# Expert results added to the output rows unit by unit, without a combine stage

### What does this kernel compute?

```python
# x: (4, 2048, 256), tokens after attention; N = 8192, E = 8, F = 1024, capacity 1280
x = x + _L0_ffn_ref(_layernorm(x, axis=-1), gate_w, wi_gate, wi_up, wo)
# inside, for each of the two choices k of a token:
valid = pos < capacity
disp = jnp.zeros((E, capacity, D)).at[eid, pos_c].add(jnp.where(valid[:, None], x_flat, 0.0))
gate = silu(einsum('ecd,efd->ecf', disp, wi_gate))
up = einsum('ecd,efd->ecf', disp, wi_up)
expert_out = einsum('ecf,edf->ecd', gate * up, wo)
out = out + jnp.where(valid[:, None], ew[:, None] * expert_out[eid, pos_c], 0.0)
```

### What was edited?

There is no combine stage, and no `x1rows` or `yrows`. Routing writes the tokens after attention straight to `out`, and writes each row's two slot weights to a small DRAM table, `wflat`. In the expert stage GpSimd gathers, for each unit, the slot weights (`w_slot`) and the output rows as they stand (`old`). VectorE computes `ysb = yp * w_slot + old` for the unit before, in the third gate column of a unit (`PUT_AT = 2`), and GpSimd scatters `ysb` to `out`. The gather of `old` for a unit waits until the scatter of the unit before has landed. ScalarE no longer copies `yp`. The weights of a unit are loaded by SyncE's queue with a row number read into a register, and no longer by GpSimd's indirect DMA. The zeroing of `yrows` in the attention stage is gone.

```diff
@@ -512,8 +510,6 @@
                         load_v(q + 1, 1 - par)
                     kind = "last" if todo is LISTS["last"] else "first" if todo is LISTS["first"] else "middle"
                     rows(par, NC - 1, number(q, use_of(kind, "M", NC - 1)) + 1)
-                    sp.dma_start(yrows[0:B * S * 2].rearrange("(p g r) d -> g p (r d)", p=P, g=4 * NQ)[ds(q * 4, 4)]
-                                 .rearrange("g p x -> p g x"), zeros[:].unsqueeze(1).to_broadcast([P, 4, ZC])).then_inc(y_zeroed, 16)
                     if kind != "last":
                         for g in range(NC - 1):
                             rows(1 - par, g, number(q, use_of(kind, "M", g)) + 1)
...
                 sp.wait_ge(gw_zeroed, 1)
                 sp.dma_start(gw[:, :, 0:E], gate_w).then_inc(gw_loaded, 16)
                 for b in range(B):
-                    sp.dma_start(x1rows[b], X[:, b]).then_inc(x1_out, 16)
+                    sp.dma_start(out[b], X[:, b]).then_inc(x1_out, 16)
                 for b in range(B):
                     sp.wait_ge(xn_done, b * J + J)
-                    sp.dma_start(xrows.rearrange("(p b j) d -> p b j d", b=B, j=J)[:, b],
+                    sp.dma_start(xrows.rearrange("(b p j) d -> p b j d", b=B, j=J)[:, b],
                                  xn[:, b]).then_inc(rows_out, 16)
                 sp.wait_ge(x1_out, 16 * B)
                 for i, src in enumerate((wi_gate, wi_up, wo)):
                     sp.dma_start(raw[:, i], src[0].rearrange("p k f -> p (k f)")).then_inc(w0_in, 16)
+                sp.wait_ge(weighed, 1)
+                sp.dma_start(wflat.rearrange("(b p j k) o -> p b (j k o)", b=B, p=P, j=J),
+                             by_row.rearrange("p (b j) k -> p b (j k)", b=B)).then_inc(weights_out, 16)
                 sp.wait_ge(rows_out, 16 * B)
                 sp.wait_ge(w0_in, 16 * PIECES)
+                sp.wait_ge(weights_out, 16)
 
...
                                allow_small_or_imprecise_dtypes=True).then_inc(consts, 1)
                 nc.gpsimd.iota(tile_no[:], pattern=[[1, TILES]], base=0, channel_multiplier=0,
                                allow_small_or_imprecise_dtypes=True).then_inc(consts, 1)
-                nc.gpsimd.iota(row_no[:], pattern=[[1, C64]], base=-HALF, channel_multiplier=C64,
-                               allow_small_or_imprecise_dtypes=True).then_inc(consts, 1)
-                nc.gpsimd.iota(spare[:], pattern=[[P, TILES]], base=2 * B * S, channel_multiplier=1,
+                nc.gpsimd.iota(row_no[:], pattern=[[S, B], [1, J]], base=-HALF, channel_multiplier=J,
                                allow_small_or_imprecise_dtypes=True).then_inc(consts, 1)
                 nc.gpsimd.iota(unit_no[:], pattern=[[1, UNITS]], base=0, channel_multiplier=0,
                                allow_small_or_imprecise_dtypes=True).then_inc(consts, 1)
...
-                then(v.tensor_tensor(W[:], W[:], valid[:], ALU.mult))
+                v.tensor_tensor(by_row.rearrange("p c k -> p k c"), W[:], valid[:], ALU.mult).then_inc(weighed, 1)
...
                 then(v.tensor_copy(rowof[:, 0:TILES], tabr[:]))
+                then(v.tensor_scalar(used[:], used[:], -float(OUTSIDE), float(OUTSIDE), ALU.mult, ALU.add))
+                then(v.tensor_tensor(tabd[:], tabr[:], used[:], ALU.add))
+                then(v.tensor_copy(dest[:, 0:TILES], tabd[:]))
                 then(v.scalar_tensor_tensor(out=tabd[:], in0=tabr[:], scalar=2.0, in1=second[:], op0=ALU.mult, op1=ALU.add))
-                then(v.tensor_tensor(tabd[:], tabd[:], spare[:], ALU.subtract))
-                then(v.tensor_tensor(tabd[:], tabd[:], used[:], ALU.mult))
-                then(v.tensor_tensor(tabd[:], tabd[:], spare[:], ALU.add))
-                then(v.tensor_copy(dest[:, 0:TILES], tabd[:]))
-
...
+    outrows = out.rearrange("b p j d -> (b p j) d")
+    PUT_AT = 2
...
-        pieces = {"raw": 2 * PIECES * KD * F, "xg": 2 * UT * D, "act_g": 2 * UNIT, "prod": 2 * UNIT, "ysb": 2 * UT * D}
+        pieces = {"raw": 2 * PIECES * KD * F, "xg": 2 * UT * D, "act_g": 2 * UNIT, "prod": 2 * UNIT, "ysb": 2 * UT * D, "old": 2 * UT * D}
+        old = at["old"].rearrange("p (a t d) -> p a t d", a=2, t=UT)
+        w_slot = sb("w_slot", [P, 2, UT, 8], F32)
...
         with nc.Block() as block:
+            @block.sync
+            def _(sp):
+                for n in range(1, UNITS):
+                    row = sp.value_load(wrow[0:1, n:n + 1], min_val=0, max_val=(E - 1) * P)
+                    if n >= 2:
+                        sp.wait_ge(w_lo_done, (n - 1) * NSL)
+                    for i, src in enumerate((wi_gate, wi_up, wo)):
+                        sp.dma_start(raw[:, n % 2, i], src.rearrange("e p k f -> (e p) (k f)")[ds(row, P)]).then_inc(w_in[n % 2][i], 16)
+
             @block.gpsimd
             def _(pool):
-                def gather_w(n):
-                    if n >= 2:
-                        pool.wait_ge(w_lo_done, (n - 1) * NSL).then_inc(passed, 1)
-                    for i, src in enumerate((wi_gate, wi_up, wo)):
-                        nc.gpsimd.indirect_dma_start(
-                            out=raw[:, n % 2, i], out_offset=None, in_=src.rearrange("e p k f -> (e p) (k f)"),
-                            in_offset=bass.IndirectOffsetOnAxis(ap=wrow[:, n:n + 1].bitcast(U32), axis=0),
-                        ).then_inc(w_in[n % 2][i], 16)
-
                 def gather_x(n):
                     if n >= 2:
                         pool.wait_ge(x_turned, n - 1).then_inc(passed, 1)
@@ -1236,22 +1237,50 @@
                             in_offset=bass.IndirectOffsetOnAxis(ap=rowof[:, n * UT + t:n * UT + t + 1].bitcast(U32), axis=0),
                         ).then_inc(x_in[n % 2], 16)
 
+                def gather_w_slot(n):
+                    if n >= 2:
+                        pool.wait_ge(y_put, (n - 1) * UT).then_inc(passed, 1)
+                    for t in range(UT):
+                        at = n * UT + t
+                        nc.gpsimd.indirect_dma_start(
+                            out=w_slot[:, n % 2, t, 0:1], out_offset=None, in_=wflat,
+                            in_offset=bass.IndirectOffsetOnAxis(ap=wsel[:, at:at + 1].bitcast(U32), axis=0),
+                            bounds_check=2 * B * S - 1, oob_is_err=False).then_inc(w_slot_in[n % 2], 16)
+
+                def gather_old(n):
+                    if n >= 2:
+                        pool.wait_ge(y_put, (n - 1) * UT).then_inc(passed, 1)
+                    if n >= 1:
+                        pool.wait_ge(y_out[(n - 1) % 2], 16 * UT * ((n + 1) // 2)).then_inc(passed, 1)
+                    for t in range(UT):
+                        at = n * UT + t
+                        nc.gpsimd.indirect_dma_start(
+                            out=old[:, n % 2, t], out_offset=None, in_=outrows,
+                            in_offset=bass.IndirectOffsetOnAxis(ap=dest[:, at:at + 1].bitcast(U32), axis=0),
+                            bounds_check=B * S - 1, oob_is_err=False).then_inc(old_in[n % 2], 16)
+
                 def scatter(n):
                     pool.wait_ge(y_put, (n + 1) * UT).then_inc(passed, 1)
                     for t in range(UT):
+                        at = n * UT + t
                         nc.gpsimd.indirect_dma_start(
-                            out=yrows, in_=ysb[:, n % 2, t], in_offset=None,
-                            out_offset=bass.IndirectOffsetOnAxis(ap=dest[:, n * UT + t:n * UT + t + 1].bitcast(U32), axis=0),
-                        ).then_inc(y_out[n % 2], 16)
+                            out=outrows, in_=ysb[:, n % 2, t], in_offset=None,
+                            out_offset=bass.IndirectOffsetOnAxis(ap=dest[:, at:at + 1].bitcast(U32), axis=0),
+                            bounds_check=B * S - 1, oob_is_err=False).then_inc(y_out[n % 2], 16)
+                nc.gpsimd.memset(w_slot[:], 0.0).then_inc(w_cleared, 1)
+                nc.gpsimd.memset(old[:], 0.0).then_inc(w_cleared, 1)
+                pool.wait_ge(w_cleared, 2).then_inc(passed, 1)
+                gather_w_slot(0)
                 gather_x(0)
-                gather_w(1)
                 gather_x(1)
                 for n in range(UNITS):
                     if n:
                         scatter(n - 1)
                     if n + 2 < UNITS:
                         gather_x(n + 2)
-                        gather_w(n + 2)
+                    gather_old(n)
+                    if n + 1 < UNITS:
+                        gather_w_slot(n + 1)
                 scatter(UNITS - 1)
                 for i in range(2):
                     pool.wait_ge(y_out[i], 16 * UT * ((UNITS + 1 - i) // 2))
@@ -1274,11 +1303,6 @@
                     act.wait_ge(prod_ready, n * FT + f + 1)
                     at_least(act, y_ready, n * UT)
                     nc.scalar.copy(h_hi[:, f], prod[:, f % 2]).then_inc(h_hi_done, 1)
-
-                def put(n, t):
-                    act.wait_ge(y_ready, n * UT + t + 1)
```

(123 more changed lines are left out.)

### What did one profiled run look like?

One profiled execution on the slowest core, in us unless ns is written; L12 is line 12 of the kernel. 1 busy time (PEld: TensorE's weight loads), 2 busy tenths in 40 slices (PEclk: granted clock), 3 DMA queues, 4 the chain that ended last, 5 costly groups with the idle time before them and its releaser, 6 DMA issues. The chain is left out here.

```text
span 3460.5 us, 64873 instructions
## 1 busy us (share of the span) xinstructions
PE 3088.0 (89%) x23334; PEld 2094.1 (61%) x23334; DVE 2700.1 (78%) x4607; ACT 2323.9 (67%) x5151; POOL 800.5 (23%) x856
## 2 busy tenths in 40 slices
PE   6875999999999999999998558999999999999980
PEld 4443344434434443344343238999999999999980
DVE  5436788898888888888885588888888888888856
ACT  2330777777778777777877457777777777777750
POOL 0001011111111111111111003444444444444420
PEclk9995899999999999999999858999999999999995
DMA  7762122111112221111120414655555555555539
GB/s 255 216 222 66 45 63 63 58 54 55 39 45 63 63 63 50 60 43 47 51 63 14 170 61 171 212 212 212 204 204 206 207 211 212 211 214 208 204 111 388
DMA packets 116998, 459.74 MB, mean 133 GB/s; under 512 B 22609, under 2 KB 24657, under 8 KB 83921
## 3 DMA queue, kind: packets, MB, share of 16 engines
q0 software_dynamic: 43872, 257.46, 20.8%
q1 hardware_dynamic: 69936, 188.81, 16.6%
q10 hardware_dynamic: 2880, 9.44, 0.7%
HBM read 343.68 MB, written 110.89 MB: 131 GB/s over the span
## 5 line engine op out<-in xcount | busy, mean ns | idle before, releaser
L609 ACT ACTIVATE probs<-scores 128x512 f32<-128x512 f32 (+3 forms) x2560 | 1226.9, 531 | 425.3 <-PE scores L754 376.7
L625 DVE TENSOR_REDUCE maxima<-fill 128x2 f32<-128x1024 f32 x768 | 909.2, 1221 | 114.0 <-PE fill L707 107.9
L1317 DVE TENSOR_TENSOR w_lo<-X,w_hi 128x512 fp32r<-128x512 f32 x852 | 575.6, 691 | 179.4 <-ACT w_hi L1266 146.7
L754 PE MATMUL scores<-Q,K 50*128 50x512 f32 (+3 forms) x2560 | 599.4, 465 | 72.6 <-ACT probs L609 51.6
L1376 PE MATMUL gu<-x_hi,w_hi 128*128 128x256 f32 x2272 | 643.9, 283 | 1.4 <-DVE x_lo L1322 1.4
L1376 PE MATMUL gu<-x_hi,w_lo 128*128 128x256 f32 x2272 | 643.6, 283 | 0.0
L1376 PE MATMUL gu<-x_lo,w_hi 128*128 128x256 f32 x2272 | 643.6, 283 | 0.0
L754 PEld LDWEIGHTS scores<-Q,K 50*128 50x128 f32 x2560 | 244.5, 187 | 647.2 <-ACT probs L609 611.6
L770 PE MATMUL acc<-probs,V 128*32 128x512 f32 (+3 forms) x5120 | 607.5, 554 | 0.9 <-POOL probs L570 0.9
L1266 ACT CAST w_hi<-X 128x512 fp32r<-128x512 f32 x852 | 514.3, 622 | 135.8 <-DMA X<-wi_up_in,wrow 121.6
L1376 PEld LDWEIGHTS gu<-x_hi,w_hi 128*128 128x128 f32 x2272 | 437.0, 192 | 1.8 <-DVE x_lo L1322 1.8
(11 more groups left out here) (199 smaller groups left out, 3833.8 us busy)
## 6 DMA issues: line engine op xcount, KB each, us to landing
qparts<-parts SPq DMA_DIRECT2D x128, 128.0 KB, 2.2
kparts<-parts SPq DMA_DIRECT2D x128, 128.0 KB, 2.3
vstore<-vst SPq DMA_DIRECT2D x16, 1024.0 KB, 4.4
Q<-qparts SPq DMA_DIRECT2D x128, 128.0 KB
K<-kparts SPq DMA_DIRECT2D x128, 128.0 KB
V<-vstore SPq DMA_DIRECT2D x16, 1024.0 KB, 15.9
yrows<-zeros SPq DMA_DIRECT2D x16, 1024.0 KB, 4.0
y_again<-yrows SPq DMA_DIRECT2D x16, 1024.0 KB, 26.7
```

Of the source, the lines that this page charges most:

```text
L609: nc.scalar.activation(probs[:, s % NP, h, c0:CH], scores[:, bank(s * QH + h, par, SB, NS * QH), c0:CH], ACT.Exp, scale=SCALE).then_inc(pr ...
L625: last = nc.vector.tensor_reduce(maxima[:, g, :, hp, t4, part], both, AXX, ALU.max)
L754: last = mm(scores[:, bank(n + a, par, SB, NS * QH), c0:CH], K[r0:r0 + KROWS, par, kt // 4, hp, kt % 4 * P:(kt % 4 + 1) * P], Q[r0:r0 + KR ...
L1317: nc.vector.tensor_tensor(w_lo[:, n % 2, i, c0:c0 + SLICE], raw[:, n % 2, i, c0:c0 + SLICE], w_hi[:, n % 2, i, c0:c0 + SLICE].bitcast(F32) ...
```

### How fast was the old version?

| what | value |
|---|---|
| time, median of 3 runs | 3459.48 us (3452.62 to 3464.3) |
| the profiled execution's own time | 3462.22 us |
| its span | 3460.5 us |
| TensorE / VectorE / ScalarE / GpSimd busy | 3088.0 / 2700.1 / 2323.9 / 800.5 us |
| stretch 2800 to 3200 us: TensorE, VectorE, ScalarE, GpSimd busy | 400.00, 323.89, 292.61, 178.86 us |
| the same stretch: granted TensorE clock, DMA share | 1.00, 0.59 |
| first matmul of the expert stage (transposes of the first unit) | 2097.62 us |
| start of TensorE's last matmul | 3360.41 us |
| start of the chain of waits in the combine stage | 3373.40 us |

### What happened to the run time?

The edit saved 2.4% of the run time.

The changed kernel took 3378.28 us (median of 4 runs, 3368.24 to 3384.13), against 3461.31 us before (4 runs, 3452.62 to 3464.3). The ratio is 0.9761, with a 95% interval of 0.9732 to 0.9791: 83 us less. The profiled execution took 3368.24 us (span 3366.5 us) and is the fastest of the four; its stages tell where the time went. "Entry" is the stretch from the start of routing's last matmul to the experts' first transposes, "units" from there to the start of TensorE's last matmul, and "tail" from there to the end of the span.

The account below looks back on a forecast made before the run. The prediction took TensorE to set the pace of the expert stage, about 17.7 us a unit. Its sum was 3459.5 - 92 (tail) + 5 (entry) = 3372 us, with 8 chances in 10 between 3362 and 3389.

Parts of the forecast that it names:

- TensorE sets the pace of the 71 units and loses no time: Expert stage: TensorE is always busy, the change takes no work from it, and units keep about 17.7 us each.
- The tail gives 92 us: After the last matmul: the combine stage goes, the span ends at about 3368 instead of 3460.5, 92 us less.
- The entry costs 5 us: Expert stage's start: GpSimd clears two tiles and issues two more gathers before the first row gather, about 5 us.
- The loop from one addition through scatter and gather of old rows to the next: Inside each unit: issues and landings take 14 to 19 us, mostly 15, and fit in 17.7 with little to spare.
- a way to the other side: Unit loop: small transfers land late behind SyncE's 3 MB, loop 19.2 us, 107 us over 71 units, 3479 us.
- The weights on another queue start earlier in the unit: Inside each unit: the three weight pieces, which landed in up to 9.4 us, start earlier on another queue.
- VectorE has room: Inside each unit: two more operations of some 0.42 us fit, as VectorE idles 3.4 us a unit.
- Attention was taken as unchanged: Attention stage before routing: the forecast's sum has no term for it.

### Why was the prediction right?

The main cause of the 83 us is the deleted combine stage. The stretch from the start of TensorE's last matmul to the end went from 100.1 to 11.2 us, and the kernel before with that stage deleted and nothing added took 3376.66 us, where the full change took 3378.28.

- **TensorE sets the pace of the 71 units and loses no time.** Right. From the first transposes to the last matmul it was 1262.79 us before and 1262.99 after.
- **The tail gives 92 us.** Right in kind, mis-sized by 3. It gave 88.9. The forecast had put the end of the span about 5 us after the last scatter's issue begins, with 2.4 us of landing and 1.5 for the closing of the block; measured were 8.2 us (3358.33 to 3366.5). The landing was no longer than forecast (2.1 us from the start of the issue). The closing was mis-sized: the DRAIN instruction with which GpSimd's queue ends the block took 5.6 us. The trace before had it too, with 7.5 us between the last scatter's landing and the combine stage.
- **The entry costs 5 us.** The term was 6.4, and one of its two causes was missed. The clears and slot weight gathers ahead of the first row gather were in the sum. Not in it was that the second unit's 3 MB of weights, now issued at once by SyncE, are in flight beside the first rows: moving only the weights to SyncE, in the kernel before, raised the entry from 10.90 to 14.30 us (the second unit's rows, too, then follow the first at once; the two are not told apart). With the row gathers put first in the changed kernel it was 14.83, not 17.32.
- **The loop from one addition through scatter and gather of old rows to the next takes mostly 15 us of 17.7 and fits.** It fits, and the 15 us were met: 15 us from one addition to the landing of the next old rows, and 0 us of waits at the additions in the steady stretch. But the terms were off both ways, and that they cancelled was luck. The forecast had counted 2.4 to 5 us for each of two landings. The scatter's (2.7 us) is covered by the issues of the row gathers and was waited for in 8 of 67 units; that of the old rows, beside the weights, took 6.6. How tight the loop is shows with the weights on GpSimd's queue again and ahead of the scatter: the scatter landed after 7.9 instead of 2.7 us, the loop took 19.4 us on average, and the kernel 3484.42 us. The forecast had named such a way to the other side, small transfers that land late behind the weights, at 3479 us, but for SyncE's queue.
- **The weights on another queue start earlier in the unit.** True, by 11 us (the same load is issued 604.25 us after the experts' first transposes, 615.53 before), but the prediction had not seen how much hangs on it. Left on GpSimd where they were, they stand behind a scatter that now waits for an addition in the next unit's third column. Landing late, they stopped ScalarE and VectorE at their splits, and the kernel took 3657.39 us. Alone, the move brings nothing: the kernel before with it took 3461.59 us, a ratio of 1.0012 (0.9997 to 1.0027). Yet the two arrangements that were tried without it both ended slower than the kernel before.
- **VectorE has room.** Right: two additions of 0.48 us (0.42 had been forecast) a unit, and 213 us of idle time left over 67 units, against 231 before.
- **Attention was taken as unchanged.** By the medians it is: the other stages give 82.4 us and the medians 83. The 11.6 us by which it was shorter in the profiled execution did not come back when the zeroing was restored (3380.33 us). An effect of a few us stays open.

The sum, 3372 us, was 6 below the measured 3378.28: 3 from the tail, 1.4 from the entry, and 1.8 because the median before was 3461.31 us beside the changed kernel and not 3459.5.

### What carries over to other kernels?

A stage that only gathers, scales and adds after the bottleneck engine has stopped can be folded into a stage where that engine never waits. Here it was worth its whole length less the new closing, and that needs the read-modify-write loop through DRAM (compute, scatter issue, landing, gather issue, landing) to be shorter than one period of the pipeline. Count that loop with landings and not with issue times. Then look at everything that stands behind the moved step in an in-order queue: here the scatter came to wait for a step in the next unit's third column, and the weights behind it had to leave that queue. Left there they cost 279 us, more than three times the gain, and put ahead of the scatter on the same queue still 106 us.

### What did the runs show of the hardware?

- A small scatter on GpSimd's queue (256 rows of 1 KB in two issues) landed in 2.4 to 2.7 us in the kernels before and after, where no weights were in flight, and in 7.9 us when 3 MB had been issued just ahead of it. A gather of 128 single floats, issued right behind the old rows, took 6.1 us to land beside weights from SyncE's queue, and 2.3 us where the weights had landed: here it was the traffic, not the size, that set it, and a queue of its own did not shield it.
- 3 MB of weights did not land sooner from SyncE's queue: the last piece after 10.8 us in the changed kernel, and after 9.2 to 9.7 from GpSimd, each counted from its own issue. What SyncE's queue gave was freedom of order, not bandwidth.
- The block in which GpSimd issues its indirect DMAs ended with a DRAIN instruction on GpSimd after the last landing: 7.5 us in the kernel before, 5.6 us in the changed one, and 2.5 and 2.8 us in the two kernels that add unit by unit with the weights on GpSimd's queue. What sets its length is not shown.
